# Windowed attention, second pass: score matmuls from the stored Q and K, with the row of maxima as a matmul of its own

### What does this kernel compute?

```python
def local_attention(q, k, v):
    ...
    sim = jnp.einsum('bhwid,bhwjd->bhwij', bq, bk)
    i = bt[:, :, None]
    j = btk[:, None, :]
    mask = (i < j) | (i > j + WINDOW) | (j == -1)
    sim = jnp.where(mask, -jnp.finfo(sim.dtype).max, sim)
    attn = jax.nn.softmax(sim, axis=-1)
    out = jnp.einsum('bhwij,bhwjd->bhwid', attn, bv)
```

### Which lines change?

The copies of Q and K to STG and STK are gone. The score block is now the sum of three matmuls: the maxima row (one row of STG) against a row of ones over all N columns, the mask against the identity over 128 columns, and K and Q from where they lie, 64 rows deep, over all N columns.

```diff
-            sA = self.op("s", lambda ss, d=sb["STG"][0:64, gs * 512:(gs + 1) * 512],
-                         s2=QTp[hb * 64: hb * 64 + 64, g * 512:(g + 1) * 512]:
-                         ss.copy(out=d, in_=s2), waits=wq, inc=self.c_cs)
...
-                ks = cc % 2
-                wk = [(self.c_ct, self.stgk_init),
-                      (self.c_cv, self.stk_ones)]
-                if self.stk_free[ks] is not None:
-                    wk = [(self.c_ct, self.stk_free[ks])]
-                kA = self.op("s", lambda ss, d=sb["STK"][0:64, ks * 128:(ks + 1) * 128],
-                             s2=KTp[hb * 64: hb * 64 + 64, jc * 128:(jc + 1) * 128]:
-                             ss.copy(out=d, in_=s2), waits=wk, inc=self.c_cs)
...
-                wsim = [(self.c_cs, kA)]
+                wsim = []
                 if self.sbk_free[sbi] is not None:
                     wsim.append(self.sbk_free[sbi])
                 if cc == 0:
-                    wsim += [(self.c_cs, sA),
-                             ((self.c_m20 if gs == 0 else self.c_m21), hp2)]
-                if N > 128:
-                    rlo, rhi = (128, N) if mcol == 0 else (0, mcol)
-                    self.op("t", lambda t, b=sbank[0:128, rlo:rhi],
-                            lh=sb["STK"][0:65, ks * 128:(ks + 1) * 128],
-                            rh=sb["STG"][0:65, gs * 512 + roff + rlo:
-                                         gs * 512 + roff + rhi]:
-                            t.matmul(b, lh, rh, start=True, stop=False),
-                            waits=wsim, inc=self.c_ct)
...
-                    st_ = self.op("t", lambda t, b=sbank[0:128, mcol:mcol + 128],
-                                  lh=sb["STK"][0:65, ks * 128:(ks + 1) * 128],
-                                  rh=sb["STG"][0:65, gs * 512 + roff + mcol:
-                                               gs * 512 + roff + mcol + 128]:
-                                  t.matmul(b, lh, rh, start=False, stop=True),
-                                  inc=self.c_ct)
...
+                    wsim.append(((self.c_m20 if gs == 0 else self.c_m21),
+                                 hp2))
+                self.op("t", lambda t, b=sbank[0:128, 0:N],
+                        rh=sb["STG"][64:65, gs * 512 + roff:
+                                     gs * 512 + roff + N]:
+                        t.matmul(b, sb["ONE"][64:65, 0:128], rh,
+                                 start=True, stop=False),
+                        waits=wsim, inc=self.c_ct)
+                self.op("t", lambda t, b=sbank[:, mcol:mcol + 128],
+                        moff=moff:
+                        t.matmul(b, sb["IDB"][:, :],
+                                 sb["MTB"][:, moff:moff + 128],
+                                 start=False, stop=False),
+                        inc=self.c_ct)
+                st_ = self.op("t", lambda t, b=sbank[0:128, 0:N],
+                              lh=KTp[hb * 64: hb * 64 + 64,
+                                     jc * 128:(jc + 1) * 128],
+                              rh=QTp[hb * 64: hb * 64 + 64,
+                                     g * 512 + roff: g * 512 + roff + N]:
+                              t.matmul(b, lh, rh, start=False, stop=True),
+                              inc=self.c_ct)
```

More of the change, by code:

```diff
@@ L1348, in b_pass2_g @@
-                self.stk_free[ks] = st_
+                    wsim.append(((self.c_m20 if gs == 0 else self.c_m21),
[6 more added lines that the diff above has]
+                        waits=wsim, inc=self.c_ct)
```

### What did one profiled run look like?

How to read it: one execution, slowest core, us unless ns; L and a number is a source line. 1 busy time by engine, 2 the same in 40 slices (tenths; PEclk the granted TensorE clock), 3 DMA queues, 4 the chain that set the end, 5 groups by cost and what they waited for, 6 DMA issues and landing times.

```text
span 5654.5 us, 44041 instructions; the slowest of 8 cores (5583.7 to 5654.5 us)
## 1 busy us (share of the span) xinstructions
PE 3166.5 (56%) x12159; PEld 1237.8 (22%) x12296; DVE 1325.7 (23%) x2856; ACT 1377.7 (24%) x3069; POOL 196.9 (3%) x168
## 2 busy tenths in 40 slices
PE   5666567566561222443556777822245555878863
PEld 3222122122120101111112333310111112333323
DVE  4000002000014333111213222133322222222227
ACT  0333332333321211222342111121133333111100
POOL 0000000000000111111000000011100000000000
PEclk7655557555565555755557999956575556877775
DMA  3000000000002000499101333400000000322231
GB/s 86 6 6 6 0 6 6 4 2 2 0 8 78 0 8 0 45 100 100 16 1 45 111 109 112 142 0 8 0 15 1 1 1 8 123 90 95 101 136 60
DMA packets 147106, 231.90 MB, mean 41 GB/s; under 512 B 53376, under 2 KB 105024, under 8 KB 146496
## 3 DMA queue, kind: packets, MB, share of 16 engines
q1 hardware_dynamic: 43264, 177.56, 9.1%
q0 software_dynamic: 102976, 51.39, 8.4%
q10 hardware_dynamic: 640, 0.13, 0.0%
HBM read 263.59 MB, written 51.45 MB: 56 GB/s over the span
## 4 chain that ended last, share of the span: by engine, by line
PE 50%; ACT 15%; issue 12%; DVE 10%; DMA 9%; POOL 2%; ACTq 1%; SPq 1%; DVEq 0%; POOLq 0%
PE PN L1369 3%; PE PA L1651 3%; PE PA L1721 3%; PE PA L1659 3%; ACT ET L674 3%; PE PB L1721 3%; DMA STG<-mscr 3%; PE PB L1055 2%; PE PA L1055 2%; PE PB L1651 2%; PE PB L1659 2%; ACT ET L1355 2%; PE PY L704 2%; PE PB L662 2%; ACT ET L687 2%
## 5 line engine op out<-in xcount | busy, mean ns | idle before, releaser
L1369 PE MATMUL PN<-ET,ARB 128*65 128x512 bf16 x448 | 200.4, 447 | 344.9 <-ACT ET L1355 273.4
L1651 PE MATMUL PA<-ARB,ARW 128*128 128x512 bf16 x692 | 189.1, 419 | 142.6 <-DVE ARB L1616 129.7
L704 PE MATMUL PY<-ET,ARB 128*65 128x512 bf16 (+3 forms) x256 | 127.9, 577 | 183.6 <-ACT ET L674 136.3
L1055 PE MATMUL PA<-ARW,HSJ 128*128 128x512 bf16 x369 | 143.4, 550 | 132.7 <-ACT HSJ L1041 86.7
L1217 DVE TENSOR_REDUCE SM<-PA 128x1 f32<-128x640 f32 (+2 forms) x128 | 92.8, 725 | 481.6 <-PE PA L1205 285.3
L1355 ACT ACTIVATE ET<-PX 128x512 bf16<-128x512 f32 x224 | 109.9, 491 | 362.1 <-PE PX L1333 362.1
L1147 PE MATMUL PA<-IDB,STG 128*128 128x128 bf16 x128 | 27.2, 265 | 295.1 <-DVE STG L1135 295.1
L1055 PE MATMUL PB<-ARW,HSJ 128*128 128x512 bf16 x378 | 140.3, 534 | 84.8 <-ACT HSJ L1041 84.0
L1321 PE MATMUL PX<-STG,STK 65*128 65x384 bf16 x224 | 88.0, 393 | 175.1 <-DMA STG<-mscr 175.1
L1659 PE MATMUL PA<-ARB,ARW 128*128 128x512 bf16 x692 | 183.2, 410 | 1.4 <-issue 0.9
L1651 PE MATMUL PB<-ARB,ARW 128*128 128x512 bf16 x688 | 175.5, 398 | 12.6 <-DMA ARW<-w1s 11.0
(11 more groups left out here) (250 smaller groups left out, 5373.3 us busy)
## 6 DMA issues: line engine op xcount, KB each, us to landing
ARW<-w1s SPq DMA_DIRECT2D x176, 512.0 KB, 3.3
ARC<-w2s SPq DMA_DIRECT2D x64, 704.0 KB, 4.4
w1s<-w1i POOLq DMA_DIRECT2D x44, 512.0 KB, 35.0
w2s<-w2p POOLq DMA_DIRECT2D x16, 704.0 KB, 31.0
ARB<-x SPq DMA_DIRECT2D x2, 4096.0 KB, 18.9
y<-ARW SPq DMA_DIRECT2D x16, 512.0 KB, 2.6
ARW<-wqkv POOLq DMA_DIRECT2D x6, 1024.0 KB, 8.9
ARW<-wkv POOLq DMA_DIRECT2D x16, 256.0 KB, 3.8
```

The lines of the kernel that those rows point to most:

```text
L704: t.matmul(b, lh, rh, start=st, stop=sp),
L1055: t.matmul(b, lh, rh, start=st, stop=sp),
L1369: t.matmul(b, lh, rh, start=st, stop=sp),
L1651: t.matmul(b, lh, rh, start=st, stop=sp),
```

### How fast was the old version?

| what | value |
|---|---|
| time, median of 2 runs | 5614.88 us (5613.6 to 5616.16) |
| profiled execution, time | 5656.23 us |
| profiled execution, span of the slowest core (core 4) | 5654.5 us, mean granted clock 0.644 |
| TensorE matmul busy, whole span | 3166.5 us (56%), 12159 matmuls |
| ScalarE busy, whole span | 1377.7 us (24%) |
| from 2380 to 2980 us (second pass of layer 0): TensorE, ScalarE busy | 279.6 us, 205.9 us; granted clock 0.50 |
| idle TensorE before the first score matmul of a group (L1321), until the maxima row has landed | 175.1 us in 64 waits |

### What was expected?

The prediction took TensorE's serial chain in the second attention pass as the bound: 5615 us before, + 120 for added columns, - 6 for the copies, - 9 for a shorter maxima wait, gave 5720 us, range 5690 to 5745.

### Faster or slower?

Run time went up by 3.9%.

The change makes the kernel slower: the ratio to the kernel before is 1.0389, 95% interval 1.0339 to 1.0438. The lowest times of the two are 5613.6 us and 5829.67 us, 216 us apart. The ratio is taken from runs that were not disturbed by a lower clock on one die; the plain median of all 11 runs after, 5870.85 us, contains such runs. The profiled execution took 5829.96 us.

A forecast was written before the change was run, and what follows sets the result against it.

The forecast's parts named there:

- The pass is one serial chain, so score columns lengthen it.: Second pass of windowed attention: in-order TensorE waits for every exponential; a key block goes from N + 128 to 2N + 128 columns.
- The added columns cost 0.107 us per 128, +120 us.: Second-pass score matmuls: 1120 additional pieces of 128 columns over 8 heads and 2 layers, at 1.2 GHz, +120 us.
- Removing the copies gives back about 6 us.: ScalarE, second pass: without the query copy the maxima transfer gains perhaps 0.1 us in each of 64 groups, -6 us.
- the key copy is always done in time: Second pass: the 0.28 us key copy begins as the exponential ends and is over before the value matmul starts.
- The transfer of the maxima keeps its wait, with 9 us less in layer 0.: Maxima row's wait, 132.9 us in first layer, stays; about one and a half fewer groups meet the weight casts, -9 us.
- The clock could rise with more busy time.: Second pass, rival: TensorE busy 47% to about 56%, clock 2.4 GHz over a third, about 5580 us; given little chance.
- a piece of 128 columns is 0.107 us, and the sum is +120 us: Second-pass score matmuls on TensorE: 70 added pieces per head, 1120 in all, each at the 1.2 GHz clock, +120 us.

### Why was the prediction wrong?

The forecast was 5720 us (5690 to 5745); measured were 5829.67 us at the lowest and a ratio of 1.0389. The direction was right and the size half of it. **The main cause of the slowdown is twofold, in TensorE's serial chain of the second pass: 1120 more pieces of 128 columns, about 120 us, and about 1060 more boundaries at which the row mode (1 row, up to 64, or more than 64) changes between matmuls, about 114 us at 0.107 us each; some 16 us of this is given back in the wait for the maxima row.** Shown: with the columns alone, at 65 or 128 rows throughout the score block, the pass took 114.4 us more; with row changes alone and no column more, it took 77.1 us more for some 784 boundaries; the change itself took 215.7 us more, 101.3 us above the columns alone; and with only the maxima matmul of the changed kernel made 65 rows deep, which takes away about 614 of its boundaries, the pass became 69.2 us shorter.

- *The pass is one serial chain, so score columns lengthen it.* Right. TensorE waited 345.0 us for the exponentials after and 344.9 us before; nothing absorbed the added work.
- *The added columns cost 0.107 us per 128, +120 us.* Right for the columns. The kernel with those columns and no additional row changes took 1.0202 times the time of before, and 114.4 us more in the pass.
- *Removing the copies gives back about 6 us.* Too small to be shown in the time: without them alone the ratio was 0.9998 (0.9945 to 1.0051). In the second layer's pass, where the cores agree best, it gave 3.9 us, where 3 were expected. The reading that the key copy is always done in time missed one case: where a block of 128 columns follows a value matmul of 256 columns directly, 18 times in each layer, its mask matmul started 0.29 us after that value matmul with the copies and 0.19 us after it without them (core 3), which makes 1.8 us per layer.
- *The transfer of the maxima keeps its wait, with 9 us less in layer 0.* About right: the median of cores 0, 1, 2, 3 and 5 fell from 132.8 to 120.0 us in layer 0, and from 44.2 to 40.6 us in layer 1.
- *The clock could rise with more busy time.* It did not: at 56% busy in the pass the granted clock stayed 0.50.
- **The step that failed** is "a piece of 128 columns is 0.107 us, and the sum is +120 us" as the whole cost on TensorE. It took the steps of 0.11 to 0.12 us from matmuls of 65, 128 and 65 rows, whose weight loads begin 0.01 us after the matmul ahead, and carried them over to matmuls of 1, 128 and 64 rows. There each matmul of 128 columns takes 0.21 to 0.23 us. A term was missing, put at nothing without a reason: 896 boundaries inside the blocks (two in each of 448), and 166 where the maxima matmul follows a value matmul of 128 rows directly and waits for nothing (counted on core 3 of after), because no step of the next head's first pass stands between them. At 0.107 us each this makes 114 us.

With that term the pass closes: 120 + 114 - 13 - 4 (the fall of the wait for the maxima row in the two layers, in which the gain from the copies shows too) = 217 us, beside 215.7 us measured; in layer 1 alone 60 + 57 - 4 = 113 us, beside 113.6 us. That the row changes cost this much is shown by the experiments; how the 17 us given back divide between the absent copies and the later arrival at each transfer is not shown for layer 0.

The evidence stood in the trace of before: the step from the first pass (64 rows) to the first score matmul (65 rows) was not hidden. A timeline of that kernel, at a block of 384 + 128 + 128 columns:

```profile
2500.32 0.31 PE L1211 MATMUL PB<-ARA 64*128 64x128 bf16 x1
2500.56 0.10 PEld L1321 LDWEIGHTS PX<-STG,STK 65*128 65x128 bf16 x1 [0.52 <-issue]
2500.57 0.50 PE L1321 MATMUL PX<-STG,STK 65*128 65x384 bf16 x1
2500.58 0.12 PEld L1325 LDWEIGHTS PX<-MTB,IDB 128*128 128x128 bf16 x1
```

From 2500.32 to 2500.57 are 0.25 us for 128 columns, at a change from 64 to 65 rows; the next load, from 65 to 128 rows, starts 0.01 us after its matmul. Both behaviours stand within four lines.

The Trainium skill says in "TensorEngine Tiling (Array Packing)", section "Key Properties", that changing the tiling mode, as distinct from the tile, drains the TensorE, and its section "Available Configurations" has modes of 128, 64 and 32 rows. If a plain matmul takes the smallest mode that holds its rows, 65 and 128 rows are one mode by that rule, and 1, 64 and 128 are three. The runs here agree: 65 to 128 rows cost nothing, and 1 to 128, 128 to 64, 64 to 65 and 65 to 64 cost about 0.11 us each (64 to 1 as well: 4515.78 to 4516.02 us in the timeline of after, 0.24 us for 128 columns). Rows may not be all of it: the matmul that spreads the reciprocal of the row sums, 1 row deep with 64 columns of weights at row 0, also lies 0.10 us too far ahead of the maxima matmul, 1 row deep with 128 columns of weights at row 64 (after, core 3; 512 columns stream in 0.43 us):

```profile
2405.15 0.60 PE L1381 MATMUL PN<-SMB,ONE 1*64 1x512 bf16 x1 [1.01 <-ACT SMB L1377]
2405.68 0.10 PEld L1307 LDWEIGHTS PX<-STG,ONE 1*128 1x128 bf16 x1 [0.44 <-issue]
```

No run separates the width of the weights from their position. It does not bear on the difference, as in the kernel before the same matmul lies as far (0.53 us from start to start) ahead of a 65-row one. Whether this is a drain or the weight load of 0.10 us coming into the open, the traces don't tell, since both could have that length here. The Trainium skill's page "TensorE: Matmul & The Clock Gate", section "The mechanism", says that a weight load overlaps a running matmul only when their row groups differ, though it also names a background weight buffer for loads that are pulled ahead. The measurement decides against the first: the load of the 128-row mask weights begins 0.01 us after a 65-row matmul that shares its rows, and is hidden.

### What carries over to other kernels?

In a serial chain on TensorE, count two things for each matmul added or reshaped: its columns at the granted clock, and whether its row mode differs from its neighbours'. Here a change of mode cost as much as 128 columns, so three matmuls of 1, 128 and 64 rows were dearer than three of 65, 128 and 65 rows with the same columns, by 101 us of the 216, though the latter kept the copies. Making only the maxima matmul 65 rows deep, with zero weights, gave 69 us back. A copy that runs on an idle engine behind a longer wait is not worth removing: taking out all 512 of them left the time as it was (0.9998, 0.9945 to 1.0051).

### What did the runs show of the hardware that was not expected?

- A matmul 1 row deep or 64 rows deep streams its columns no faster than one of 65 rows: behind the wait for the maxima row, the record of 512 columns is 0.58 us both at 1 and at 65 rows, and elsewhere it is 0.60 us both at 1 and at 64 rows. The ends of such records are modelled, but the starts agree: from a maxima matmul 1 row deep to the mask matmul are 0.21 us at 128 columns (4553.04 to 4553.25) and 0.54 us at 512 (4516.02 to 4516.56), so 384 columns more take 0.33 us, and 1.2 GHz makes it 0.32.
- At 1.2 GHz a change between matmuls of up to 64 rows and of more costs 0.10 to 0.11 us, whichever way it goes, and so does one from 64 rows to 1: 0.22 us from start to start for 128 columns, against 0.11 us without it.
- Two matmuls of the same 64 rows in succession (first pass) do not pay it, so the price belongs to the change and not to shallow matmuls.
- Two matmuls of 64 rows that read different halves of the rows ran side by side: with the mask matmul of the kernel before made 64 rows deep (rows 0 to 63), it began 0.01 us after a first-pass matmul of rows 64 to 127 and 512 columns (2397.15 and 2397.14 us, core 3), instead of behind it. This happened in about 30 of the 112 blocks of 128 columns. Where the first-pass matmul had rows 0 to 63 as well, the mask matmul began 0.29 us after one of 384 columns.
